# A perceiver layer on one core: subtraction and exp two steps ahead, query weights split in the first stage, last pair divided in the next block, expert ranks as squares

### What is the reference?

```python
def _L0_xattn_ref(latents, context, Wq, Wk, Wv, Wo):
    hidden_states = jnp.concatenate([context, latents], axis=1)
    q = (latents @ Wq).reshape(b, q_len, N_KV_HEADS, N_GROUPS, HEAD_DIM)
    k = (hidden_states @ Wk).reshape(b, kv_len, N_KV_HEADS, HEAD_DIM)
    v = (hidden_states @ Wv).reshape(b, kv_len, N_KV_HEADS, HEAD_DIM)
    scores = jnp.einsum('bqhgd,bkhd->bhgqk', q, k) * scale
    attn = jax.nn.softmax(scores.astype(jnp.float32), axis=-1).astype(q.dtype)
    out = jnp.einsum('bhgqk,bkhd->bqhgd', attn, v)
    return out.reshape(b, q_len, N_HEADS * HEAD_DIM) @ Wo
...
def _L0_ffn_ref(x, A, B, Wr):
    logits = flat @ Wr.T
    topk_vals, topk_idx = jax.lax.top_k(logits, TOP_K)
    sparse = jnp.full_like(logits, neg_inf)
    sparse = sparse.at[rows, topk_idx].set(topk_vals)
    gates = jax.nn.softmax(sparse, axis=-1)
    mid = jnp.einsum('tf,erf->ter', flat, A)
    all_deltas = jnp.einsum('ter,eor->teo', mid, B) * SCALE
    delta = jnp.sum(gates[:, :, None] * all_deltas, axis=1)
...
x = x + _L0_xattn_ref(_layernorm(x, axis=-1), ctx_4096, L0_xattn_Wq, L0_xattn_Wk, L0_xattn_Wv, L0_xattn_Wo)
x = x + _L0_attn_ref(_layernorm(x, axis=-1), L0_attn_qkv_w, L0_attn_out_w, L0_attn_gate_w, L0_attn_norm_w)
x = x + _L0_ffn_ref(_layernorm(x, axis=-1), L0_ffn_A, L0_ffn_B, L0_ffn_Wr)
```

### What does the change do?

- Subtraction and exp of a slot run two steps ahead of the value product (`AHEAD = 2`).
- The high and low parts of all 16 pairs of query weights are made by GpSimd in the key stage, 1 MB read and 2 MB written to DRAM per pair, three pairs per chunk; cross attention loads both parts (2 MB a pair) and no longer splits.
- The maximum is spread by four products of a broadcast column and the identity, without ScalarE's four diagonal pieces; 8 instead of 12 of a pair's 16 query parts come ahead of the spread (`FILL`).
- In the first round the queries of pair 1 are laid over 14 steps instead of 4.
- The last pair's sums and product are copied by ScalarE at the end of the block; the reciprocals, the product and the store are done within the Wo block.
- The mixture ranks experts in whole 4x4 squares instead of column by column; its filler products go from 18 to 10, and one early exp on ScalarE is added.

```diff
@@ project_keys_values
+        def split_query(sp, m, load=True):
+            if m is not None:
+                sp.wait_ge(wq_hi_ready, m)
+                sp.dma_start(wq_drams[0][bass.ds(m - 1, 1)].rearrange("h p k d -> p (h k) d"), f32(hT_hi[:, :, :])).then_inc(wq_stored, 16)
+                sp.wait_ge(wq_lo_ready, m)
+                sp.dma_start(wq_drams[1][bass.ds(m - 1, 1)].rearrange("h p k d -> p (h k) d"), f32(hT_lo[:, :, :])).then_inc(wq_stored, 16)
+            if load:
+                sp.dma_start(wq_raw, wq[bass.ds(0 if m is None else m, 1)].rearrange("h p k d -> p (h k) d")).then_inc(wq_in, 16)
...
+            with sp.Fori(0, NCHUNK - 3) as c:
                 sp.wait_ge(c_lo_ready, c + 1)
                 load(sp, c + 2)
-                store(sp, c, VT)
+                split_query(sp, 3 * c + 1)
+                store(sp, c, VT, 3 * c + 2)
...
         @block.gpsimd
         def _(pool):
-            pool.wait_ge(first_hi_ready, 1)
-            pool.tensor_tensor(first_lo, first_raw, f32(first_hi), ALU.subtract).then_inc(first_lo_ready, 1)
+            for m in range(PAIRS):
+                pool.wait_ge(wq_in, 16 * m + 16)
+                pool.wait_ge(wq_stored, 32 * m + 32)
+                pool.tensor_copy(hT_hi[:, :, :], wq_raw).then_inc(wq_hi_ready, 1)
+                pool.wait_ge(wq_hi_ready, m + 1)
+                pool.tensor_tensor(hT_lo[:, :, :], wq_raw, f32(hT_hi[:, :, :]), ALU.subtract).then_inc(wq_lo_ready, 1)
@@ cross_attention
-FILL = 12
+FILL = 8
 KEEP = 3
+AHEAD = 2
...
-        def load_weight(sp, m):
-            sp.wait_ge(w_lo_ready, m - 1)
-            sp.dma_start(w_raw[:, :, :], wq[bass.ds(m, 1)].rearrange("h p k d -> p (h k) d")).then_inc(w_in, 16)
+        def load_weight(sp, m, first=False):
+            if not first:
+                sp.wait_ge(q_done, m)
+            for tile, dram in zip((w_hi, w_lo), wq_drams):
+                sp.dma_start(f32(tile[:, :, :]), dram[bass.ds(m, 1)].rearrange("h p k d -> p (h k) d")).then_inc(w_in, 16)
...
-                if j + 1 < J:
-                    act_exp(act, n, j + 1, not has_prev, not has_next)
+                if j + AHEAD < J:
+                    act_exp(act, n, j + AHEAD, not has_prev, not has_next)
...
-                if j + 1 < J:
-                    dve_shift(dve, n, j + 1)
+                if j + AHEAD < J:
+                    dve_shift(dve, n, j + AHEAD)
...
+            act.wait_ge(pv_done, J * PAIRS)
+            act.wait_ge(o_stored[0], 16 * (PAIRS // 2) + 16)
+            act.activation(o_out, o_ps[:, :], ACT.Copy).then_inc(o_copied, 1)
+            act.wait_ge(sum_spread, PAIRS)
+            act.activation(last_pair.sums, t_ps[:, :], ACT.Copy).then_inc(last_pair.copied, 1)
...
-            for c in range(W // P):
-                dve_inverse(dve, LAST, c)
-            dve.wait_ge(inverse_ready, 4 * PAIRS + 4)
-            dve.wait_ge(pv_done, J * PAIRS)
-            dve.wait_ge(o_stored[0], 16 * (PAIRS // 2) + 16)
-            dve.tensor_tensor(o_out, o_ps[:, :], inverse[:, :], ALU.mult).then_inc(o_ready, 1)
...
-            pe.wait_ge(diag_ready, (W // P) * (n + 1))
+            pe.wait_ge(max_ready, n + 1)
             if not first:
                 pe.wait_ge(shifted, J * n)
-            pe.matmul(r_ps[:, :], ones[:, :], diag[:, :], start=True, stop=True).then_inc(spread, 1)
+            for b in range(W // P):
+                last = pe.matmul(r_ps[:, b * P:(b + 1) * P], max_q[:, b:b + 1].to_broadcast([P, P]), ident[:, :],
+                                 start=True, stop=True)
+            last.then_inc(spread, 1)
...
-                if 4 <= j < 8:
-                    pe_query(pe, 1, 4 * (j - 4), 4 * (j - 3))
+                if 1 <= j <= 14:
+                    pe_query(pe, 1, j - 1 + min(j - 1, 2), j + min(j, 2))
@@ lora_mixture
-            keep_clock(pe, ahlT_ps[:, :], wra_hi[:, 0, :], hT_hi[:, 0:2, :], 18)
-            pe.wait_ge(gr_ready, QT * EXPERTS)
+            keep_clock(pe, ahlT_ps[:, :], wra_hi[:, 0, :], hT_hi[:, 0:2, :], 10)
+            pe.wait_ge(gr_ready, QT)
...
+            dve.tensor_tensor(level[:, :, :, :], own, other, ALU.is_equal).then_inc(small, 1)
+            dve.tensor_tensor(below[:, :, :, :], own, other, ALU.is_lt).then_inc(small, 1)
...
-            for t in range(QT):
-                for j in range(EXPERTS):
-                    for rows, op in ((slice(j + 1, EXPERTS), ALU.is_le), (slice(0, j), ALU.is_lt)):
-                        if rows.start < rows.stop:
-                            dve.tensor_scalar(beaten[:, t, rows, j], lm[:, t, rows], lm[:, t, j:j + 1], None, op).then_inc(small, 1)
-                            count += 1
```

More of the change, by code:

```diff
@@ L248, in load, with store @@
             sp.dma_start(c_raw[:, :, :], ctxT[bass.ds(c, 1)].rearrange("c p k n -> p (c k) n")).then_inc(c_in, 16)
-        def store(sp, c, tiles):
+        def split_query(sp, m, load=True):
[6 more added lines that the diff above has]
+                sp.dma_start(wq_raw, wq[bass.ds(0 if m is None else m, 1)].rearrange("h p k d -> p (h k) d")).then_inc(wq_in, 16)
+        def store(sp, c, tiles, pairs=None):
             n = tiles * P
             for g in range(KVH):
+                if pairs is not None and g == KVH - 1:
+                    split_query(sp, pairs)
                 at = bass.ds(c * CCHUNK, n)
@@ L258, in store @@
                 sp.dma_start(k_drams[1][g, :, at], f32(k_lo[:, g % 2, 0:n])).then_inc(k_stored[g % 2], 16)
+            if pairs is not None:
+                split_query(sp, pairs + 1)
             sp.wait_ge(v_copied, VT * (c + 1) + tiles)
@@ L656, in act_slot @@
             if has_next:
-                act_diag(act, n + 1)
                 act_output(act, n, not has_prev)
-                act_exp(act, n + 1, 0)
+                for j in range(AHEAD):
+                    act_exp(act, n + 1, j, last=last and u == 2)
         @block.scalar
@@ L756, in dve_peak, with dve_max @@
             dve.tensor_tensor(peak[:, 0, :], s_ps[:, 2 * b + 1, :], peak[:, 0, :], ALU.max).then_inc(peak_done, 1)
-        def dve_max(dve, n):
+        def dve_max(dve, n, first=False):
             dve.wait_ge(peak_turned, n + 1)
+            if not first:
+                dve.wait_ge(spread, n)
             dve.tensor_reduce(max_q[:, :], t_ps[:, :].rearrange("p (b n) -> p b n", n=P), AX.X, ALU.max).then_inc(max_ready, 1)
@@ L803, in dve_slot @@
                 dve_max(dve, n + 1)
-                dve_shift(dve, n + 1, 0)
+                for j in range(AHEAD):
+                    dve_shift(dve, n + 1, j)
         @block.vector
@@ L1012, in _ @@
                     load(sp, 2 * (i + 1) + par, par)
+                if last_pair is not None and i == 2:
+                    last_pair.store(sp)
                 prefetch(sp, i)
@@ L1138, in _, with __init__, dve_inverse, dve_output @@
                 keep_clock(pe, y_ps[:, 0, 0, :], proj.s_hi[1][:, 0, 0:P], proj.w_hi[1][:, 0, 0:BANK], 9)
+class LastPair:
+    def __init__(self, a, shared, oT_dram, stored):
+        self.out, self.oT_dram, self.stored = shared.out, oT_dram, stored
+        self.sums = shared.stage[:, 0:W]
+        self.inverse = shared.stage[:, W:2 * W]
+        self.copied = a.sem("last_copied")
+        self.inverted = a.sem("last_inverted")
+        self.ready = a.sem("last_ready")
+    def dve_inverse(self, dve, c):
+        at = slice(c * P, (c + 1) * P)
+        dve.wait_ge(self.copied, 1)
+        dve.reciprocal(self.inverse[:, at], self.sums[:, at]).then_inc(self.inverted, 1)
+    def dve_output(self, dve):
+        out = self.out[:, :, :].rearrange("p h n -> p (h n)")
+        dve.wait_ge(self.inverted, W // P)
+        dve.tensor_tensor(out, out, self.inverse, ALU.mult).then_inc(self.ready, 1)
+    def store(self, sp):
+        sp.wait_ge(self.ready, 1)
+        sp.dma_start(self.oT_dram[HEADS - 2:HEADS].rearrange("h p n -> p h n"), self.out[:, :, :]).then_inc(self.stored, 16)
 class PairWeights:
@@ L1572, in _ @@
         def _(dve):
-            dve.memset(beaten[:, :, :, :], 0.0).then_inc(lm_copied, 1)
+            for i in range(EXPERTS):
+                for value, to in ((1.0, slice(0, i)), (0.0, slice(i, EXPERTS))):
+                    if to.start < to.stop:
+                        dve.memset(earlier[:, :, i, to], value).then_inc(lm_copied, 1)
+            set_up = 2 * EXPERTS - 1
             dve.wait_ge(lm_ready, 1)
             dve.tensor_copy(lm[:, :, :], lm_ps[:, :, :]).then_inc(lm_copied, 1)
-            dve.wait_ge(lm_copied, 2)
+            dve.wait_ge(lm_copied, set_up + 1)
@@ L1602, in _ @@
-            for t in range(QT):
-                for x in range(EXPERTS):
-                    r = slice(x * LORA, (x + 1) * LORA)
-                    dve.tensor_scalar(gr[:, t, r], ones[:, 0:LORA], gates[:, t, x:x + 1], None, ALU.mult).then_inc(gr_ready, 1)
+            square = [P, QT, EXPERTS, EXPERTS]
+            own = lm[:, :, :].unsqueeze(3).to_broadcast(square)
```

(10 more changed lines are left out.)

127 lines of the change are left out of this document (58 added, 69 removed).

### What does the profiler show before the change?

One profiled execution on the slowest core, in us unless ns is written; L12 is line 12 of the kernel. 1 busy time (PEld: TensorE's weight loads), 2 busy tenths in 40 slices (PEclk: granted clock), 3 DMA queues, 4 the chain that ended last, 5 costly groups with the idle time before them and its releaser, 6 DMA issues. The chain is left out here.

```text
span 2041.5 us, 26881 instructions
## 1 busy us (share of the span) xinstructions
PE 1986.4 (97%) x9709; PEld 1523.2 (75%) x9709; DVE 1238.1 (61%) x1308; ACT 991.7 (49%) x1077; POOL 742.4 (36%) x329
## 2 busy tenths in 40 slices
PE   9999999889999999999999999988999999999998
PEld 7888888766666666666666666545889999999886
DVE  4322221267787767787777787785756666666555
ACT  4211111156666666666666676653634544444441
POOL 0000000027877777787677786661000000000200
PEclk9999999999999999999999999998999999999998
DMA  7334312400012100311012200014735555444471
GB/s 282 130 133 145 113 62 103 179 25 21 27 67 73 45 27 27 113 38 56 6 47 93 70 6 6 6 57 175 272 135 185 185 185 183 180 178 152 155 249 55
DMA packets 63006, 216.72 MB, mean 106 GB/s; under 512 B 5377, under 2 KB 23297, under 8 KB 55489
## 3 DMA queue, kind: packets, MB, share of 16 engines
q1 hardware_dynamic: 62912, 215.54, 29.6%
HBM read 179.34 MB, written 36.18 MB: 106 GB/s over the span
## 5 line engine op out<-in xcount | busy, mean ns | idle before, releaser
L689 POOL TENSOR_TENSOR xa_sums<-xa_sums,stage 128x1024 f32<-128x1024 f32 x150 | 362.2, 2415 | 80.5 <-ACT stage L633 75.4
L879 PE MATMUL xa_o_ps<-stage,xa_v 128*128 128x512 f32 x768 | 364.1, 597 | 6.9 <-ACT stage L633 6.9
L747 DVE TENSOR_TENSOR xa_peak<-xa_s_ps,xa_peak 128x1024 f32<-128x1024 f32 x224 | 274.3, 1224 | 139.7 <-PE xa_s_ps L113 139.3
L111 PE MATMUL xa_s_ps<-xa_qT_hi,split 128*128 128x512 f32 x544 | 312.1, 574 | 9.7 <-ACT xa_rows L609 4.6
L609 ACT ACTIVATE xa_rows<-xa_s_ps 128x1024 f32<-128x1024 f32 x208 | 213.5, 1027 | 143.6 <-DVE xa_peak L747 113.8
L766 DVE TENSOR_TENSOR xa_rows<-xa_rows,xa_r_ps 128x1024 f32<-128x1024 f32 x208 | 248.4, 1195 | 0.0
L879 PEld LDWEIGHTS xa_o_ps<-stage,xa_v 128*128 128x128 f32 x768 | 144.4, 190 | 129.6 <-issue 110.8
L113 PE MATMUL xa_s_ps<-xa_qT_hi,split 128*128 128x512 f32 x544 | 214.4, 394 | 0.0
L112 PE MATMUL xa_s_ps<-xa_qT_lo,split 128*128 128x512 f32 x544 | 212.2, 390 | 0.0
L689 POOL TENSOR_TENSOR xa_sums<-xa_sums,xa_probs 128x1024 f32<-128x1024 f32 x75 | 179.0, 2387 | 28.1 <-ACT xa_probs L633 24.2
L633 ACT ACTIVATE stage<-xa_rows 128x1024 f32<-128x1024 f32 x144 | 152.2, 1057 | 67.8 <-DVE xa_rows L766 65.4
(11 more groups left out here) (298 smaller groups left out, 4563.6 us busy)
## 6 DMA issues: line engine op xcount, KB each, us to landing
pair_raw<-in_w_qk SPq DMA_DIRECT2D x15, 2048.0 KB, 7.7
pair_raw<-in_w_gv SPq DMA_DIRECT2D x15, 2048.0 KB, 7.7
full<-in_wo SPq DMA_DIRECT2D x16, 1024.0 KB, 5.0
pair_raw<-in_w_out SPq DMA_DIRECT2D x16, 1024.0 KB, 5.0
xa_w_raw<-in_wq SPq DMA_DIRECT2D x15, 1024.0 KB, 5.5
full<-in_ctxT SPq DMA_DIRECT2D x7, 2048.0 KB, 8.5
kT_hi_scratch<-kv_k_hi SPq DMA_DIRECT2D x32, 256.0 KB, 2.2
kT_lo_scratch<-kv_k_lo SPq DMA_DIRECT2D x32, 256.0 KB, 3.5
```

What stands on the lines that cost most here:

```text
L111: pe.matmul(out, w_hi, m_hi, start=first, stop=False)
L689: pool.tensor_tensor(sums[:, :, :], sums[:, :, :], probs[j % KEEP], ALU.add).then_inc(added, 1)
L747: dve.tensor_tensor(peak[:, :, :], s_ps[:, 2 * b:2 * b + 2, :], peak[:, :, :], ALU.max).then_inc(peak_done, 1)
L879: last = pe.matmul(o_ps[:, :], v[:, at], probs[j % KEEP][:, t, :], start=j == 0 and t == 0, stop=j == J - 1 and t == 1)
```

### How fast was the old version?

| | before |
|---|---|
| time, median of 3 runs | 2043.46 us (2041.3 to 2802.07) |
| time of the profiled execution | 2043.28 us |
| its span | 2041.5 us |
| TensorE (PE) busy | 1986.4 us, 97% |
| VectorE (DVE) busy | 1238.1 us, 61% |
| ScalarE (ACT) busy | 991.7 us, 49% |
| GpSimd (POOL) busy | 742.4 us, 36% |
| HBM read, written | 179.34 MB, 36.18 MB |
| a 1024 KB load of query weights, issue to landing | 5.5 us |
| a GpSimd subtraction of 128x2048 (L334) | 4.6 us |
| TensorE idle at the other changes of block, after its queue (PEq) | 1.6, 0.7, 2.4 and 2.8 us |

### Faster or slower?

Change in run time: -0.28%.

The changed kernel takes 2036.7 us (median of 8 runs) against 2043.6 us before (median of 8 runs): a ratio of 0.9972, 95% interval 0.996 to 0.9985. One of the runs of before was in a slow state (2802.07 us) and is left out of the ratio. The changed kernel is faster by 0.3%, and about 6 to 7 us of the 13 that were forecast came in. The profiled execution spans 2035.1 us against 2041.5.

The account below looks back on a forecast made before the run. TensorE was taken to bound the kernel almost everywhere, leaving only its idle time at the edges to win. The terms 4 + 2 + 4 + 3 + 2 - 2 gave 13 us less, 2030 us, with a range of 2019 to 2044 us.

Parts of the forecast that it names:

- The middle of the kernel: Cross attention's middle: TensorE idle 8 of 770 us, so lighter ScalarE, VectorE and GpSimd work buys nearly nothing.
- the first term of the sum: Value product, mostly last slot: two steps ahead cuts the waits for exp (6.9 us, five times) by about 4 us.
- the zero for new losses: Key stage: no loss expected despite 9 MB more per chunk; the sum has no term for the loop's turns.
- Two steps ahead: Last slot mostly, where no scores fill the time: about 4 us of the value product's waits for exp go.
- No loss in the key stage: Key stage: DMA share rises from 0.32 to near 0.9, but TensorE's inputs have slack, so no loss.
- The danger: Key stage: SyncE's queue, waiting for GpSimd between key stores, falls behind; some 5 us a chunk, kernel about 2060 us.
- Ready weights: First round: 4.7 us split-weight wait and some score-copy waits go, pair 2's load exposes some 2 us; net 4.
- The laying over 14 steps: First round: thinner filling, with ready parts, removes the weight wait and some waits for copied scores; within the net 4 us.
- Wo boundary: Change of block before Wo: with the reciprocals moved out, 5.0 us becomes about 2; 3 saved.
- Mixture: Mixture: eight filler products less at 0.24 us save 2 us; the ranking chain shrinks about as much.
- Spread: Wait for the diagonal, 4.2 us in two places: 2 us saved, as the maximum is still awaited.
- The 2 us more for eight short records: Spread: eight records at about 0.14 us replace two of half a microsecond; plus 0.15 us in 16 slots, 2 us.

### Why was the prediction wrong?

The forecast was 2030 us, 13 us faster; measured were 2036.7 us and 6.9 us faster, inside the range of 2019 to 2044 us but about half of the gain. The middle of the kernel, where TensorE was already busy almost without a gap, did not move, as forecast. What failed is the first term of the sum, two steps of lead against the waits for exp, and the zero for new losses in the key stage and at the loop's turns. The terms:

- **Two steps ahead takes 4 us from the last slot's waits for exp: wrong.** Put alone into the kernel before it made it no faster (2046.4 us beside 2043.9, ratio 0.9999 to 1.0019), and those waits were 7.7 us instead of 6.8. The step that failed is to treat the row of waits as one that a longer lead shortens. It is three waits: 2.6 us for the slot's first exp, which no lead inside the slot reaches; 1.4 us behind ScalarE's high parts for the next block; and 2.6 us (3.5 with two steps) behind VectorE's low parts for it, 5 to 6 us in one piece that no lead of one step bridges. With those low parts on GpSimd and the loop unrolled, the second step was worth 1.4 us of waits.
- **No loss in the key stage: wrong, by 4.2 us.** The danger had been named, as 5 us a chunk; it came as 4.2 us in all, 2.6 us of waits and 1.7 us of low clock behind one. With the same bytes issued by GpSimd the stage took 382.4 us instead of 387.1; with the order kept and most of the bytes left out, 384.1 us, of which 1.7 us are low clock before the first split. So the cause is key stores standing behind waits for GpSimd in one queue, while transfers are slow: the waits between them come to 131 us in all, and with GpSimd's own queue the key stores were no quicker to land (7.3 us against 6.8) and yet nothing was lost.
- **The turn of the loop was not in the sum: 5.7 us.** The two slots after a turn took 64.6 us instead of 61.7 and 61.8. With the loop unrolled they took 60.7 us and the kernel 2028.4 us (ratio 0.9924 against 0.9972). In the first of them TensorE waited 0.8 us longer for instructions than before, and 1.7 us for a row that ScalarE copied late; in the second 1.0 us longer for instructions, and it lost 1.7 us to the low clock. The late row goes with the 2 MB weight load moved away from the turn (ScalarE idle for 4.0 us instead of 7.0), and as well with one step ahead, where the two slots took 62.5 and 62.7 us. The longer waits for instructions stay in both runs, and their cause is open.
- **Ready weights: 4 us forecast, 7.5 us measured** over first round and slot 0. The wait of 4.7 us had a stay at 1.2 GHz behind it, 1.7 us, that the forecast did not count. The laying over 14 steps, counted in the 4 us, gave nothing net: with 4 steps again the two stretches summed to the same 106.7 us.
- **Wo boundary: 3 us forecast, about 5 us measured.** The wait fell from 5.0 to 0.9 us, and the first 10 us of Wo ran at full clock instead of 0.78. Undoing this part alone gave 2040.7 us and made the two stretches around the boundary 5.0 us longer; by the ratios to before (0.9987 and 0.9972) the whole kernel lost 3 us.
- **Mixture: 2 us in the sum, for fillers and chain together; 4.3 us measured.** The 2 us were right for the reason given: the shorter chain with fewer fillers saved 2.3 us. The other 1.9 us, which the forecast did not have, are the clock of the closing products, 0.89 instead of 0.53: in both executions it fell to 1.2 GHz 12.9 us into the block, when the changed kernel, 2.3 us earlier, had most of them done. That the term came out twice its size is luck.
- **Spread: 2 us less waiting forecast, 2.6 us measured**, half of it within the first round counted above. The 2 us more for eight short records did not come: the eight took 1.16 us at the last spread, the two before 1.12, and the ordinary slots took 60.7 us in both kernels.

The main cause of the measured outcome is that the lead gave none of its 4 us, and that of some 16 us gained (first round and slot 0 7.5, last slot and Wo block 4.4, mixture 4.3) 10 us were given back in two places where TensorE had been nearly gapless: the key stage (4.2) and the loop's turns (5.7). The terms that came out larger than forecast, 3.5 us at the ready weights and 2.3 us in the mixture, covered part of that, in good part by the clock. A combined kernel with GpSimd's own queue, one step ahead, the load away from the turn, the low parts on GpSimd, the filling over 8 steps and the loop unrolled took 2017.8 us.

Of the clock: a stretch's length here also hangs on TensorE's granted clock. The 4.0 us by which the last slot was shorter with one step ahead (46.7 against 50.7) came at nearly equal waits (8.2 against 7.7) and a clock of 1.00 against 0.87, and 1.7 of the 4.0 us at the turns were low clock too. So the 7 us by which one step ahead beat the changed kernel are not all shown to be its doing. Single runs with the same mean clock over the whole kernel still differ by 5 to 6 us (0.995: 2034.2 against 2029.2 us; 0.994: 2034.1 against 2028.0), so the clock over the whole kernel does not explain most of the 7 us either. Where they come from stays open beyond the late row at the turn.

### What carries over to other kernels?

When work is moved to a stage with idle engines, ask which queue its transfers stand in and what stands behind them: the same 3 MB a pair cost 4.7 us in SyncE's queue (1.7 of it low clock) and nothing in GpSimd's own. When an engine is late, list its waits one by one, and look for the longest single piece on the engine that feeds it, before giving it more lead. When fillers run beside a chain, shortening both saves what the longer one saves, not the sum. And count the turns of a loop as a cost: here about 1 us each in the kernel before, 3.9 us after with a large load at the same moment, and 1.9 us with the load or the second step taken away, where the clock did not fall.

### What did the runs show of the hardware?

- After a turn of the loop ScalarE stood idle for 7.0 us, with nothing in the profile to wait for, while 2 MB moved, and for 4.0 us in the run where the load was elsewhere; TensorE stood 1.6 us. The Trainium skill (Runtime: NRT & Kernel Launch, Instruction fetch mechanics) says that a taken branch breaks sequential prefetch: where its target lies outside the two pages at hand, the target page is fetched by DMA before execution goes on. The trace agrees: the instruction queues moved 6 packets (0.06 MB) from 742 to 752 us, at the turn, against 1 in the same stretch of the unrolled run, and without the turn the slots fell to 60.7 us.
- Eight records of 128x128 (four products) took 1.16 us at the last spread, two of 128x512 (one product) 1.12 us, in float32; the slots around them took 60.73 against 60.69 us.
- Of the nine executions with the changed kernel's key stage, the five in which TensorE waited 2.1 to 3.7 us for low keys near 152 us ran 3.4 us or more at 1.2 GHz from the end of that wait on, and the four whose waits were 1.6 us or less did not.
- The last slot ran at mean granted clocks from 0.87 to 1.00 in different runs. Where nothing in it differed it took 50.7 to 51.0 us at 0.87 and 49.6 to 49.9 us at 0.90. With one step ahead, at 1.00, TensorE's busy time was 36.8 us against 41.4, more than most parts of this change are worth. The 8 runs of the changed kernel spread from 2034.1 to 2041.9 us; the longest had a mean clock of 0.990, the two shortest 0.994 and 0.995.
